# Loads, halo copies, sign doubling, border corrections and stores dealt out anew over the queues and engines

### Which function is being tuned?

```python
def _dynamic(x, w1, b1, w2, b2):           # L0, L2, L3
    b, c, h, w = x.shape
    pooled = x.mean(axis=(2, 3))
    hdn = jax.nn.relu(pooled @ w1 + b1)
    kernels = (hdn @ w2 + b2).reshape(b, NK, K, K)
    xg = x[:, :NK].reshape(1, b * NK, h, w)
    wgt = kernels.reshape(b * NK, 1, K, K)
    out = lax.conv_general_dilated(xg, wgt, (1, 1), [(1, 1), (1, 1)], feature_group_count=b * NK, ...)
    return out.reshape(b, NK, h, w)

def _signs(x, W):                          # L1
    return lax.conv_general_dilated(sign(x), sign(W), (1, 1), [(1, 1), (1, 1)], ...)

def _gn(v, G=16, eps=1e-5): ...            # zero mean, unit variance in groups of 2 channels

x = x + _dynamic(_gn(x), L0...)
x = x + _signs(_gn(x), L1_conv_W)
x = x + _dynamic(_gn(x), L2...)
x = x + _dynamic(_gn(x), L3...)
```

### Which lines change?

The loads of x are split between two queues: SyncE issues those of patch 0, ScalarE those of patch 1, five pairs ahead and then one more each time a pair has been loaded. In the first depthwise stage the halo copies are split anew (SyncE rows and columns, GpSimd the corners), each for two pairs at once. The doubling of the signs goes from SyncE's queue to GpSimd's. In the last depthwise stage GpSimd issues rows and corners, SyncE only the four column copies, and the border corrections are done by VectorE. The stores of the result go from ScalarE's queue to SyncE's, both halves, after the copies of the batch two further on.

```diff
--- before.py
+++ after.py
@@ -53,6 +53,7 @@
 EARLY_SLOTS = 4
 LATE_SLOTS = 5
 IN_FLIGHT = 3
+LOADS_AHEAD = 5
 BANKS = 2 * THIRDS
 BEHIND = 2
@@ -147,13 +148,16 @@
              (HALF + RIGHT, 8, 8, HALF, 8, 0), (RIGHT, 8, 8, 0, 8, 1),
              (HALF + 6, 1, 1, 127, 1, -WS - 1), (14, 1, 1, 56, 1, -WS + 1),
              (HALF + 22, 1, 1, 71, 1, WS - 1), (30, 1, 1, 0, 1, WS + 1)]
-FIRST_ROWS = [(0, 16, 8, 56, 1, -WS), (1, 16, 8, HALF + 56, 1, -WS),
-              (2, 16, 8, 0, 1, WS), (3, 16, 8, HALF, 1, WS)]
-FIRST_COLS = [(LEFT, 8, 8, HALF + 7, 8, -1), (HALF + LEFT, 8, 8, HALF + 3, 8, 0),
-              (RIGHT, 8, 8, 4, 8, 0), (HALF + RIGHT, 8, 8, 0, 8, 1),
-              (14, 56, 2, 60, 63, -WS), (30, 56, 2, 4, 63, WS),
-              (6, 1, 1, 127, 1, -WS - 1), (HALF + 14, 1, 1, 56, 1, -WS + 1),
-              (22, 1, 1, 71, 1, WS - 1), (HALF + 30, 1, 1, 0, 1, WS + 1)]
+FIRST_SIDES = [(0, 16, 8, 56, 1, -WS), (1, 16, 8, HALF + 56, 1, -WS),
+               (2, 16, 8, 0, 1, WS), (3, 16, 8, HALF, 1, WS),
+               (LEFT, 8, 8, HALF + 7, 8, -1), (HALF + LEFT, 8, 8, HALF + 3, 8, 0),
+               (RIGHT, 8, 8, 4, 8, 0), (HALF + RIGHT, 8, 8, 0, 8, 1)]
+FIRST_CORNERS = [(14, 56, 2, 60, 63, -WS), (30, 56, 2, 4, 63, WS),
+                 (6, 1, 1, 127, 1, -WS - 1), (HALF + 14, 1, 1, 56, 1, -WS + 1),
+                 (22, 1, 1, 71, 1, WS - 1), (HALF + 30, 1, 1, 0, 1, WS + 1)]
+
+SP_COPIES = [FIRST_SIDES, LATE_COLS, LATE_COLS[:4]]
+POOL_COPIES = [FIRST_CORNERS, LATE_ROWS, LATE_ROWS + LATE_COLS[4:]]
 
 
 def shape_constants():
@@ -219,20 +223,17 @@
 def parts_of(d, b):
 
     first = b * BATCH_PAIRS
-    if d == 0 or slot_of(d, first) == LATE_SLOTS - 1:
+    if d > 0 and slot_of(d, first) == LATE_SLOTS - 1:
         return [(first, 1), (first + 1, 1)]
     return [(first, BATCH_PAIRS)]
 
 
-def copies_until(bt, rows):
+def copies_until(bt, kinds):
 
     total = 0
     for t in range(bt % IN_FLIGHT, bt + 1, IN_FLIGHT):
         d, b = t // BATCHES, t % BATCHES
-        if rows:
-            total += len(FIRST_ROWS) if d == 0 else len(LATE_ROWS) * len(parts_of(d, b))
-        else:
-            total += len(FIRST_COLS if d == 0 else LATE_COLS) * len(parts_of(d, b))
+        total += len(kinds[d]) * len(parts_of(d, b))
     return total
@@ -345,8 +346,8 @@
         first_half = sem("first_half")
         acc_full = [sem(f"acc_full{k}") for k in range(THIRDS)]
         acc_free = [sem(f"acc_free{k}") for k in range(THIRDS)]
-        halo_rows = [sem(f"halo_rows{k}") for k in range(IN_FLIGHT)]
-        halo_cols = [sem(f"halo_cols{k}") for k in range(IN_FLIGHT)]
+        sp_halos = [sem(f"sp_halos{k}") for k in range(IN_FLIGHT)]
+        pool_halos = [sem(f"pool_halos{k}") for k in range(IN_FLIGHT)]
         ones_in = sem("ones_in")
         border_done = sem("border_done")
         stage_clean = sem("stage_clean")
@@ -420,11 +421,58 @@
             elif d == 2:
                 wait_evicted(eng, PAIRS + pair + 1)
 
+        def double_signs(eng, w):
+
+            eng.wait_ge(sign_loaded[w % 2], 16 * 4 * (w // 2 + 1 + (FIRST_LOADS - 1) * (w % 2 == 0)))
+            of = sign_in[w % 2][:, 0:PLANES * PLANE].rearrange("p (h n) -> p h n", h=2)
+            row = 8 * PLANE
+            up, odd = of[0:SUBS], of[2 * SUBS:3 * SUBS]
+            down, even = of[3 * SUBS:P], of[SUBS:2 * SUBS]
+            for to, source in ((up[:, :, row:4 * row], odd[:, :, 0:3 * row]),
+                               (down[:, :, 0:3 * row], even[:, :, row:4 * row]),
+                               (up[:, :, PITCH:row], odd[:, :, 3 * row:4 * row - PITCH]),
+                               (down[:, :, 3 * row:4 * row - PITCH], even[:, :, PITCH:row])):
+                eng.dma_start(to, source).then_inc(sign_doubled[w % 2], 16)
+
+        def wait_halos(eng, bt):
+            eng.wait_ge(sp_halos[bt % IN_FLIGHT], 16 * copies_until(bt, SP_COPIES))
+            eng.wait_ge(pool_halos[bt % IN_FLIGHT], 16 * copies_until(bt, POOL_COPIES))
+
+        def fix_strips(eng, d, pair, kinds):
+
+            of = halo[:, 2 * slot_of(d, pair):2 * slot_of(d, pair) + 2]
+            by_patch = of.rearrange("p c (g w) -> p c g w", w=WS)
+            strips = (of[:, :, 0:WS], of[:, :, N - WS:N], by_patch[:, :, :, 0], by_patch[:, :, :, WS - 1])
+            for kind in kinds:
+                inside = C_INSIDE + 4 * min(d, 1) + kind
+                last = eng.tensor_scalar(strips[kind], strips[kind], cst[:, inside:inside + 1],
+                                         fill[:, d % 2, kind, pair:pair + 1], ALU.mult, ALU.add)
+            return last
+
         def write_signs(eng, b, words, done):
             src = part(A_STAGE + (b % 2) * STAGE_BYTES, BATCH_CH * STAGED, F16)
             src = src.rearrange("p (c n) -> p c n", c=BATCH_CH)
             eng.dma_start(signs[:, b * BATCH_CH:(b + 1) * BATCH_CH, words], src[:, :, words]).then_inc(done, 16)
 
+        def load_pair(eng, patch, g):
+
+            at = slice(HALF * (1 - patch), HALF * (2 - patch))
+            if g < PAIRS - 1:
+                eng.dma_start(y[at, 2 * g:2 * g + 2, :].rearrange("p c n -> p (c n)"),
+                              patch_rows(x, patch, slice(2 * g, 2 * g + 2)).rearrange("m j c n -> m j (c n)"))\
+                    .then_inc(loaded[g], 16)
+                return
+            for k in range(THIRDS):
+                for c in range(C - 2, C):
+                    eng.dma_start(y[at, c, k * KN:(k + 1) * KN],
+                                  patch_rows(x, patch, slice(c, c + 1))[:, :, 0, k * KN:(k + 1) * KN])\
+                        .then_inc(last_loaded[k], 16)
+
+        def store_pair(eng, patch, g):
+            eng.dma_start(patch_rows(out, patch, slice(2 * g, 2 * g + 2)).rearrange("m j c n -> m j (c n)"),
+                          y[HALF * patch:HALF * (patch + 1), 2 * g:2 * g + 2, :]
+                          .rearrange("p c n -> p (c n)")).then_inc(stored[g], 16)
+
         def patch_rows(dram, patch, chans):
 
             rows = dram.rearrange("(m h j) c g w -> h m j c (g w)", h=2, j=4)[patch]
@@ -435,12 +483,12 @@
 
         @block.sync
         def _(sp):
-            def cols(bt):
+            def copies(bt):
                 d, b = bt // BATCHES, bt % BATCHES
                 for first, count in parts_of(d, b):
                     wait_ring(sp, d, first + count - 1)
                     wait_source(sp, d, first + count - 1)
-                    copy_halo(sp, FIRST_COLS if d == 0 else LATE_COLS, d, first, count, halo_cols[bt % IN_FLIGHT])
+                    copy_halo(sp, SP_COPIES[d], d, first, count, sp_halos[bt % IN_FLIGHT])
 
             def load_signs(w, chans):
@@ -453,38 +501,14 @@
                         signs[q:q + SUBS, chans, w * WROWS * PITCH // 2:(w * WROWS * PITCH + PLANE) // 2]
                         .rearrange("x c n -> c x n")).then_inc(sign_loaded[w % 2], 16)
 
-            def double_signs(w):
-
-                sp.wait_ge(sign_loaded[w % 2], 16 * 4 * (w // 2 + 1 + (FIRST_LOADS - 1) * (w % 2 == 0)))
-                of = sign_in[w % 2][:, 0:PLANES * PLANE].rearrange("p (h n) -> p h n", h=2)
-                row = 8 * PLANE
-                up, odd = of[0:SUBS], of[2 * SUBS:3 * SUBS]
-                down, even = of[3 * SUBS:P], of[SUBS:2 * SUBS]
-                for to, source in ((up[:, :, row:4 * row], odd[:, :, 0:3 * row]),
-                                   (down[:, :, 0:3 * row], even[:, :, row:4 * row]),
-                                   (up[:, :, PITCH:row], odd[:, :, 3 * row:4 * row - PITCH]),
-                                   (down[:, :, 3 * row:4 * row - PITCH], even[:, :, PITCH:row])):
-                    sp.dma_start(to, source).then_inc(sign_doubled[w % 2], 16)
-
             sp.dma_start(cst[:], consts[:, 0:C_KEPT]).then_inc(params_in, 16)
             sp.dma_start(raw, w_dense).then_inc(params_in, 16)
-            for g in range(PAIRS - 1):
-                for patch in range(2):
-                    at = slice(HALF * (1 - patch), HALF * (2 - patch))
-                    sp.dma_start(y[at, 2 * g:2 * g + 2, :].rearrange("p c n -> p (c n)"),
-                                 patch_rows(x, patch, slice(2 * g, 2 * g + 2)).rearrange("m j c n -> m j (c n)"))\
-                        .then_inc(loaded[g], 16)
-            for k in range(THIRDS):
-                for patch in range(2):
-                    at = slice(HALF * (1 - patch), HALF * (2 - patch))
-                    for c in range(C - 2, C):
-                        sp.dma_start(y[at, c, k * KN:(k + 1) * KN],
-                                     patch_rows(x, patch, slice(c, c + 1))[:, :, 0, k * KN:(k + 1) * KN])\
-                            .then_inc(last_loaded[k], 16)
+            for g in range(PAIRS):
+                load_pair(sp, 0, g)
 
             sp.wait_ge(cleared, 1)
             for bt in range(BATCHES):
-                cols(bt)
+                copies(bt)
 
 
             wait_multiplied(sp, PAIRS - 2)
@@ -497,7 +521,6 @@
```

(76 more changed lines are left out.)

### What does the profiler show before the change?

The page is one execution under the profiler, slowest core; times in us unless marked ns, Lnnn a source line. Parts: engine busy times, 40 slices in busy tenths (PEclk is TensorE's granted clock), DMA queues, the critical chain, the costliest instruction groups (busy, mean ns, idle before and its releaser), DMA issues.

```text
span 641.9 us, 9220 instructions; the slowest of 8 cores (633.9 to 642.0 us)
## 1 busy us (share of the span) xinstructions
PE 364.2 (57%) x3368; PEld 197.6 (31%) x3368; DVE 325.9 (51%) x919; ACT 231.3 (36%) x443; POOL 247.7 (39%) x370
## 2 busy tenths in 40 slices
PE   0000068666576770566666888786578564656354
PEld 0000044233233340444444654342235232223122
DVE  0643358625252310478899979786847533323121
ACT  0536551444444440346676405342330122212112
POOL 7000014134343200456676727644664232553420
PEclk9999996988897885888788769997976888878678
DMA  8999981445555364999990444565552578868667
GB/s 191 198 206 265 272 210 41 98 117 119 120 117 122 76 84 104 115 134 132 131 131 2 76 109 106 105 110 108 103 83 46 112 225 203 213 163 200 156 178 221
DMA packets 50969, 88.27 MB, mean 138 GB/s; under 512 B 36519, under 2 KB 39338, under 8 KB 46398
## 3 DMA queue, kind: packets, MB, share of 16 engines
q1 hardware_dynamic: 35816, 48.57, 37.3%
q0 software_dynamic: 11536, 19.53, 18.2%
q10 hardware_dynamic: 3574, 19.61, 9.9%
HBM read 36.55 MB, written 23.99 MB: 94 GB/s over the span
## 4 chain that ended last, share of the span: by engine, by line
SPq 25%; DMA 24%; PE 19%; DVE 9%; ACT 8%; POOL 7%; issue 4%; ACTq 2%; POOLq 0%; DVEq 0%
PE acc L1011 15%; DMA arena<-y 10%; DMA arena<-signs 8%; SPq L381 8%; SPq L474 7%; ACT arena L649 4%; POOL arena L555 4%; SPq L481 4%; SPq L467 3%; POOL arena L381 3%; DMA signs<-arena 3%; DMA y<-x 3%; ACT y L625 2%; SPq L451 2%; ACTq L713 2%
## 5 line engine op out<-in xcount | busy, mean ns | idle before, releaser
L1011 PE MATMUL acc<-y,arena 64*64 64x384 f32 x1152 | 242.0, 566 | 85.0 <-POOL arena L555 61.8
L1011 PE MATMUL acc<-arena 64*64 64x384 f32 x1152 | 241.8, 566 | 39.6 <-ACT y L625 29.7
L555 POOL TENSOR_SCALAR arena<-arena,cst,fill 128x48 f32<-128x48 f32 (+1 forms) x192 | 90.1, 489 | 194.0 <-DMA arena<-y 119.8
L1011 PEld LDWEIGHTS acc<-y,arena 64*64 64x64 f32 x1152 | 104.6, 154 | 171.3 <-issue 128.8
L625 ACT ACTIVATE y<-acc 128x768 f32<-128x768 f32 x100 | 80.6, 806 | 206.9 <-PE acc L1011 168.5
L1011 PEld LDWEIGHTS acc<-arena 64*64 64x64 f32 x1152 | 96.1, 154 | 68.3 <-issue 36.0
L972 PE MATMUL acc<-b_sb,cst 128*128 128x288 f32 x126 | 48.3, 548 | 91.1 <-DMA y<-x 84.0
L578 POOL TENSOR_TENSOR y<-arena,y 128x1536 f32<-128x1536 f16 x18 | 64.8, 3630 | 69.2 <-DVE arena L914 69.2
L1087 PE MATMUL acc<-arena,wd 128*64 128x384 fp8e4 (+2 forms) x768 | 62.3, 332 | 45.6 <-DMA arena<-arena 45.6
L381 POOL DMA_DIRECT2D arena<-y x114 | 62.3, 552 | 14.4 <-PE acc L1011 13.7
L972 PEld LDWEIGHTS acc<-b_sb,cst 128*128 128x128 f32 x126 | 31.9, 262 | 104.7 <-issue 88.4
(11 more groups left out here) (78 smaller groups left out, 288.1 us busy)
## 6 DMA issues: line engine op xcount, KB each, us to landing
out<-y ACTq DMA_DIRECT2D x32, 576.0 KB, 7.6
y<-x SPq DMA_DIRECT2D x30, 576.0 KB, 39.7
arena<-y POOLq DMA_DIRECT2D x52, 141.0 KB, 5.2
arena<-signs SPq DMA_DIRECT2D x20, 250.0 KB, 7.4
arena<-x POOLq DMA_DIRECT2D x32, 141.0 KB, 6.7
arena<-arena SPq DMA_DIRECT2D x12, 375.0 KB, 4.5
signs<-arena POOLq DMA_DIRECT2D x7, 625.0 KB, 4.0
arena<-y SPq DMA_DIRECT2D x26, 144.0 KB
```

The costliest lines, as they stand in the source:

```text
L555: fix = nc.gpsimd.tensor_scalar(strips[kind], strips[kind], cst[:, inside:inside + 1], fill[:, d % 2, kind, pair:pair + 1], ALU.mult, ALU.add)
L1011: nc.tensor.matmul(acc[patch * HALF:(patch + 1) * HALF, 2 * k + odd, 0:KN], own[:, int(is_halo)], moving, start=not upper, stop=bool(upper))\
```

### What were the times without the change?

| | |
|---|---|
| time, median of 2 runs | 650.29 us (649.7 to 650.88) |
| the profiled execution's own time | 644.43 us |
| its span on the slowest core | 642.0 us (cores 633.9 to 642.0) |
| mean granted TensorE clock, by core | 0.844 to 0.858 |
| busy: PE, DVE, ACT, POOL | 364.2, 325.9, 231.3, 247.7 us |
| DMA moved, mean rate | 88.27 MB, 138 GB/s |

### Did it help?

New time over old: 1.0175, so slower.

The changed kernel takes 661.42 us (661.4 to 661.44) against 650.29 us: ratio 1.0175, 95% interval 1.0150 to 1.0199. It is slower by 1.75%, where 630 us was forecast. Of the four executions behind the median of 675.11 us further on, two fell in a second, slower state of the chip (a die at a lower clock); the other two took 672.44 and 674.64 us, and the ratio rests on these.

What follows compares the result with a forecast made beforehand. The prediction took the last depthwise stage to be held by a round through GpSimd, with DMA close behind. It summed -16 (borders) - 6 (dense) + 2 (stores) = -20 us, from 650.3 to 630 us, range 615 to 644.

Steps and rivals of the forecast that it cites:

- A second queue brings nothing: Load of x: one queue already fills the DMA engines (1.02 in 20 to 40 us), so a second gains nothing.
- The first depthwise stage I leave as it was.: First depthwise stage: forecast left as it was, with no gain or loss in the sum.
- 16 us won by moving the borders: Last depthwise stage: borders moved from GpSimd to VectorE shorten the round by 2.2 us, about 16 us over seven rounds.
- The round: Last depthwise stage: 16.3 us a round through GpSimd; 4.3 us of borders leave, 2.1 us of corner copies come back.
- 4.3 us for the borders on GpSimd: Last depthwise stage: border part of GpSimd's round, 536.21 - 531.91, which the change gives to VectorE.
- The start of the stage: Last depthwise stage: the forecast has no term for its start.
- The traffic: Last depthwise stage: DMA engines 0.86 busy at 222 GB/s, which a quicker stage soon meets; hence no more than 16 us.
- Stores on SyncE, 2 us lost.: Last depthwise stage: stores share SyncE's queue with half of the copies; 2 us taken back, mostly at the end.
- the strongest way to slower: Last stage: four stores ahead of SyncE's halo copies cost 5 us a round, 30 us, 660 us; slower by over 2% 0.07.
- Dense stage.: Dense stage: SyncE no longer waits for one window's loads before issuing the next; 1 us a window, 6 us for six.
- The second depthwise stage stayed as it was: Second depthwise stage: copies unchanged, so left as it was, with no gain or loss in the sum.

### Why was the prediction wrong?

The main cause: the change lost time at its front, in two places that the forecast priced at nothing. The kernel went from 650.29 to 661.42 us, where 630 us was forecast. With ScalarE's constants issued ahead of its loads of x, it took 643.29 us; with the halo copies of the first depthwise stage made for one pair at a time, 648.12 us; with both, 621.18 us, 0.958 of the time before. Nothing else had to be undone to turn a loss of 1.75% into a gain of 4.2%.

- **"A second queue brings nothing" to the loads of x.** The step priced this at zero; the stretch up to the first hidden layer grew by 18.9 us. The forecast looked at bandwidth and saw a full machine (busy share 1.02 at 205 GB/s between 20 and 40 us). It missed that the change puts five loads of 576 KB ahead of ScalarE's constants. VectorE makes its masks from those constants and ScalarE starts its statistics after the masks, so ScalarE's start moved from 20.9 to 58.5 us. ScalarE issues its sixth and later loads between statistics, so its queue stood still as well, and the last load landed at 108.9 instead of about 91 us. With the order put right the stretch took 93.0 us, 5.9 less than before the change, with 265 GB/s in the same window at an unchanged busy share: a busy share of 1 was not the limit that I took it for. The Trainium skill, "DMA: Bandwidth & Descriptors", section "Queues, rings and completion order", says that on each DMA engine a queue's descriptors are consumed in ring order. The trace agrees so far as the order goes: the five loads were in by 26 us, the last constant at 57.3 us. The other 31 us are the constants' own. In that time ScalarE's queue moved 0.31 MB in 649 packets, while SyncE's moved 6.26 MB in 975: small packets made slow progress beside large ones. Even with nothing ahead on their queue the constants had landed only at 20.4 us before the change.

- **"The first depthwise stage I leave as it was."** Wrong by 11.3 us. The change copies halos for two pairs of channels at once. There are four slots; a copy of two pairs waits until the second of its slots is free, one pair later than SyncE's copies of single pairs did (GpSimd's four row copies spanned two pairs before as well). TensorE's waits at the batch boundaries rose from 12.7 to 23.3 us. With single pairs they disappeared and the stage took 151.4 us against 168.1 with the change and 156.8 before it. That the merging costs is shown by this run; that it costs by the later start, rather than by the size of a copy, is read from the code and the waits. The diff had this in one word, `d == 0` turned into `d > 0`, and the forecast passed over it.

- **The last stage: 16 us won by moving the borders, 2 lost on stores.** Net 14 us forecast, 6.4 measured (153.3 to 146.9), and not by the mechanism named. With the borders back on GpSimd and all else as changed, the kernel took 661.71 us against 661.42, and the stage 141.1 us in its profile, less than with the change: the move won nothing. Three steps failed.
  - The round. The forecast took 2.2 us off each of seven rounds. There are five between the six borders, and they fell from 18.4 to 17.3 us; of that, moving the borders gave 0.5. Its 4.3 us for the borders on GpSimd held 0.5 us of issuing the next copy, and the 2.4 us that VectorE needs for them were not put in.
  - The start of the stage, priced at nothing. GpSimd had corrected the first two batches before the stage's hidden layer was ready. VectorE does it after its first weights, and TensorE's first matmul comes 15.3 us after the hidden layer instead of 7.6.
  - The traffic. The forecast noted the 0.86 busy share and yet booked the full saving. With half the bytes of the stores and as many issues, the stage fell by 20.5 us to 126.4 and a round to 14.0 us: bytes are a large part of what holds it.

- **Stores on SyncE, 2 us lost.** This step had the wrong sign, and the strongest way to slower, halo copies held up behind stores on SyncE, did not come true as a net loss. With the stores back on ScalarE the kernel took 675.11 us, more than with them on SyncE, and the last stage 154.0 instead of 146.9 us. So the 6.4 us won there fit the move of the stores, less what the borders cost. The gain lies ahead of the first of the six borders (20.7 us after the first matmul with the stores on SyncE, 28.5 us with them on ScalarE), not in the rounds. Which part is ScalarE's time (up to 5.6 us for an issue) and which the order that SyncE imposes on stores and copies was not separated.

- **Dense stage.** 6 us forecast, 4.1 measured in the medians. No run tested this step alone, so the reason given, that SyncE issues loads without waiting for the doubling, isn't shown. The second depthwise stage stayed as it was, as forecast (108.6 and 108.5 us).

### What carries over to other kernels?

When a queue is given more to do, list what already stands on it and who waits for that; small constants that start the first computation go ahead of bulk loads. When copies are merged, ask when the last of their destination slots comes free: a merged copy starts with the latest of its parts. When work moves to another engine, look where it lands in that engine's program, at the first round as well as in the steady ones: here it gave 0.5 us a round and took 7.8 us at the start. In this kernel's last stage, where the DMA engines are about 0.87 busy, half the store bytes were worth 20.5 us and the move of the borders nothing.

### What did the runs show of the hardware?

- The mean DMA busy share doesn't tell the rate: 205 GB/s and 265 GB/s both read 1.02 between 20 and 40 us, once with all loads on SyncE's queue and once split over two. On the one queue alone it was 258 GB/s at 1.01 between 60 and 70 us. The halo copies issued beside the loads differ too, and what made the difference wasn't isolated.
- Small constants travel slowly beside bulk loads: 0.31 MB in 649 packets took about 31 us on ScalarE's queue while SyncE's moved 6.26 MB in 975 packets. With nothing ahead of them on their queue the last of the same constants, issued by 4.5 us, landed at 17.8 and 20.4 us.
- Issuing a DMA isn't a fixed cost. ScalarE took 0.45 us for one of its small constants at the start and up to 5.6 us (median 0.6) for a store of 576 KB in the last stage; SyncE took 0.58 to 0.89 us for a halo copy in the first depthwise stage and up to 4.18 us in the last.
- The same eight border corrections (128 partitions by 48 elements each) took GpSimd 3.78 us and VectorE 2.44 us.
